# An LSTM recurrence in parallel segments: the order of the gate matmuls, of one wait and of one addition

### What does this kernel compute?

```python
xW = jnp.einsum('ntd,dg->ntg', x, Wx) + b          # x: 32 x 256 x 256
def step(carry, xw_t):
    prev_h, prev_c = carry
    a = xw_t + prev_h @ Wh
    i = jax.nn.sigmoid(a[:, :Hdim])
    f = jax.nn.sigmoid(a[:, Hdim:2 * Hdim])
    o = jax.nn.sigmoid(a[:, 2 * Hdim:3 * Hdim])
    g = jnp.tanh(a[:, 3 * Hdim:])
    next_c = f * prev_c + i * g
    next_h = o * jnp.tanh(next_c)
    return ((next_h, next_c), next_h)
c0 = jnp.zeros_like(h0)
_, hs = jax.lax.scan(step, (h0, c0), jnp.swapaxes(xW, 0, 1))
return x + jnp.swapaxes(hs, 0, 1)
```

### Which lines change?

TensorE finishes bank 0 through both blocks of h before it starts bank 1; the matmuls are the same. VectorE adds up c of block 0 before it multiplies i*g of block 1 (in all steps), and waits for the renewed `h_hat` before it makes float32 h, not between h and delta.

```diff
@@ -632,9 +632,9 @@
                     t = s.t
                     pe.wait_ge(s_hi[0], t)
                     recur(s, IFG0, 0)
-                    recur(s, IFG1, 0)
                     pe.wait_ge(s_hi[1], t)
                     recur(s, IFG0, 1).then_inc(s_ifg[0], 1)
+                    recur(s, IFG1, 0)
                     recur(s, IFG1, 1).then_inc(s_ifg[1], 1)
                     recur(s, O, 0)
                     recur(s, O, 1).then_inc(s_o, 1)
@@ -810,8 +810,8 @@
                     forget(0)
                     enter(0)
                     forget(1)
+                    next_c(0)
                     enter(1)
-                    next_c(0)
                     next_c(1)
                     if s is MAIN[-1]:
                         break
@@ -827,10 +827,10 @@
                         fresh_h(s, 0)
                         fresh_h(s, 1)
                     else:
+                        if s.hat_needed:
+                            dve.wait_ge(s_hat, s.hat_needed)
                         full_h(s, 0)
                         full_h(s, 1)
-                        if s.hat_needed:
-                            dve.wait_ge(s_hat, s.hat_needed)
                         delta_h(s, 0)
                         delta_h(s, 1)
                     if s.last and (s.place % DELTA_CHUNK == DELTA_CHUNK - 1 or s.place == SEG_LEN - 2):
```

### What did one profiled run look like?

One profiled execution on the slowest core, in us unless ns is written; L12 is line 12 of the kernel. 1 busy time (PEld: TensorE's weight loads), 2 busy tenths in 40 slices (PEclk: granted clock), 3 DMA queues, 4 the chain that ended last, 5 costly groups with the idle time before them and its releaser, 6 DMA issues.

```text
span 166.1 us, 6534 instructions; the slowest of 8 cores (162.7 to 166.1 us)
## 1 busy us (share of the span) xinstructions
PE 149.8 (90%) x2556; PEld 124.4 (75%) x2558; DVE 115.7 (70%) x585; ACT 93.7 (56%) x448; POOL 18.0 (11%) x35
## 2 busy tenths in 40 slices
PE   6179968889999999998999999999999999999970
PEld 2034635567788777798899999999999999999960
DVE  1149579998998977766855765756766776867775
ACT  3030768777778767756555655565565454454450
POOL 5055140000000000000000000000002112112111
PEclk9957999999999999999999999999999999999998
DMA  3889100000000000000000000000000010100110
GB/s 63 182 194 299 53 0 8 0 4 0 0 4 2 4 0 0 6 4 0 6 4 0 4 4 0 6 6 0 4 4 6 2 67 4 67 2 4 69 47 16
DMA packets 2485, 4.75 MB, mean 29 GB/s; under 512 B 528, under 2 KB 1040, under 8 KB 2448
## 3 DMA queue, kind: packets, MB, share of 16 engines
q1 hardware_dynamic: 2448, 4.27, 9.6%
HBM read 3.22 MB, written 1.05 MB: 26 GB/s over the span
## 4 chain that ended last, share of the span: by engine, by line
PE 60%; DVE 23%; ACT 9%; issue 8%; DVEq 0%
PE psum L618 24%; PE psum L537 17%; PE psum L606 11%; PE psum L530 7%; DVE prod L802 5%; DVE prod L797 4%; ACT tanh_c L475 4%; ACT sig_if L466 4%; DVE delta L763 3%; DVE h_f L752 3%; DVE c L808 2%; DVE xw_coarse L724 2%; PE psum L561 1%; DVE x_lo L729 1%; DVE h_hat L757 1%
## 5 line engine op out<-in xcount | busy, mean ns | idle before, releaser
L618 PE MATMUL psum<-h_hat,wh_hi 128*128 128x64 f16 x880 | 55.9, 193 | 1.2 <-DVE h_hat L757 1.1
L466 ACT ACTIVATE sig_if<-psum 128x128 f32<-128x128 f32 x110 | 30.9, 281 | 36.5 <-PE psum L618 36.2
L797 DVE TENSOR_TENSOR prod<-sig_if,c 128x64 f32<-128x64 f32 x110 | 24.6, 224 | 26.6 <-ACT sig_if L466 26.6
L618 PE MATMUL psum<-h_hat,wh_lo 128*128 128x64 f16 x576 | 42.4, 192 | 0.0
L618 PEld LDWEIGHTS psum<-h_hat,wh_hi 128*128 128x128 f16 x880 | 40.3, 97 | 2.6 <-DVE h_hat L757 2.0
L606 PE MATMUL psum<-xw_hi,eye_scaled 128*128 128x192 f32 (+1 forms) x108 | 34.9, 324 | 0.9 <-ACT tanh_g L468 0.9
L475 ACT ACTIVATE tanh_c<-c 128x64 f32<-128x64 f32 x110 | 22.2, 248 | 17.0 <-DVE c L808 17.0
L618 PEld LDWEIGHTS psum<-h_hat,wh_lo 128*128 128x128 f16 x576 | 31.0, 97 | 0.0
L606 PE MATMUL psum<-xw_lo,eye_scaled 128*128 128x192 f32 (+1 forms) x108 | 29.4, 273 | 0.0
L468 ACT ACTIVATE tanh_g<-psum 128x64 f32<-128x64 f32 x110 | 25.4, 231 | 0.0
L802 DVE TENSOR_TENSOR prod<-sig_if,tanh_g 128x64 f32<-128x64 f32 x110 | 24.1, 219 | 0.0
(11 more groups left out here) (83 smaller groups left out, 164.2 us busy)
## 6 DMA issues: line engine op xcount, KB each, us to landing
wx_raw<-Wx SPq DMA_DIRECT2D x2, 512.0 KB, 7.9
x_sb<-x SPq DMA_DIRECT2D x2, 512.0 KB, 7.9
wh_raw<-Wh SPq DMA_DIRECT2D x4, 256.0 KB, 9.6
y<-y_sb SPq DMA_DIRECT2D x3, 256.0 KB, 2.5
y<-y_sb SPq DMA_DIRECT2D x1, 128.0 KB, 1.9
y<-y_sb SPq DMA_DIRECT2D x2, 64.0 KB, 1.7
eye_sb<-eye SPq DMA_DIRECT2D x1, 64.0 KB, 9.3
bias_sb<-bias SPq DMA_DIRECT2D x1, 4.0 KB, 9.7
```

The costliest lines, as they stand in the source:

```text
L466: nc.scalar.activation(sig_if[:, m].rearrange("p f c -> p (f c)"), gate_psum(s, m)[:, 0:2 * COLS], ACT.Sigmoid, scale=unscale).then_inc(s_ ...
L618: done = nc.tensor.matmul(gate_psum(s, bank)[:, at * COLS:(at + 1) * COLS], weights[:, k, r], state[:, k, first:first + COLS], start=False ...
L797: nc.vector.tensor_tensor(prod[:, m, F], sig_if[:, m, F], c[:, m, state], ALU.mult).then_inc(s_prod[m], 1)
```

### How fast was the old version?

| what | value |
|---|---|
| time, median of 3 runs | 167.6 us (167.31 to 167.63) |
| profiled execution, its own time | 167.88 us |
| span in its trace, slowest core | 166.1 us (cores: 162.7 to 166.1 us) |
| mean granted TensorE clock of that core | 0.976 of full speed |
| busy: TensorE matmul, weight load | 149.8 us (90%), 124.4 us (75%) |
| busy: VectorE, ScalarE, GpSimd | 115.7 us (70%), 93.7 us (56%), 18.0 us (11%) |
| chain that ended last | TensorE 60%, VectorE 23%, ScalarE 9%, issue 8% |

### What did the forecast say?

In delta steps a loop through all three engines, 2.45 us round, was taken as the bound, no engine's total. 1.28 us (16 steps) + 0.57 us (19 steps) = 1.85 us slower: 169.4 us, between 168.3 and 170.5.

### What happened to the run time?

New time over old: 1.0142, so slower.

The changed kernel takes 169.86 us (169.46 to 170.04, 4 runs) against 167.45 us (4 runs of the kernel before): ratio 1.0142, 95% interval [1.0111, 1.0174]. It is 2.41 us slower.

A forecast was written before the change was run, and what follows sets the result against it.

The forecast's parts named there:

- The sum: Whole kernel: 0.08 us more in 16 delta steps, 0.03 in 19, together 1.85 us slower, 169.4 us.
- The direction: Whole kernel: expected slower, with chance 0.79, against same 0.08 and faster 0.13.
- the 16 without the h_hat wait: Delta steps with no wait for h_hat between h and delta: 0.08 us longer each, 1.28 us together.
- the 19 with it: Delta steps with the h_hat wait between float32 h and delta: 0.03 us longer each, 0.57 us together.
- The loop through block 1: Delta step, from i*g of block 1 to the first sigmoid: sigmoid at 98.52 us instead of 98.44.
- The later c: VectorE, block 1: c waits 0.28 us for its i*g, so it starts at 97.14 us instead of 96.99.
- The new matmul order: TensorE, delta steps: bank 0 needs six matmuls, not nine; sigmoid 0.28 us after block 1's three start; 0.07 us won.
- The h_hat wait: VectorE, 19 of 35 delta steps: moved ahead of float32 h it falls into idle time, saving 0.05 us each.
- The coarse steps: Steps before the delta steps: change taken as near zero, since TensorE has projections to fill its time.
- The way it might have been faster: VectorE: c of block 1 follows its i*g without waiting; some 3.4 us won, 164.2 us; chance of faster 0.13.

### Why was the prediction right, and where two of its steps were wrong?

**The main cause.** The order of the additions on VectorE made the kernel slower: c of block 0 ahead of i*g of block 1. Alone it takes the kernel from 167.63 to 171.45 us; put back in the changed kernel it takes 169.86 to 166.30 us. With it, i*g of block 1 and the c that needs it stand next to each other in VectorE's queue, and the c starts 0.25 us after its i*g, where two operations that don't need each other start 0.13 us apart. So c and h of block 1 come 0.11 us later in a step, the deltas of both blocks are queued behind them, and no engine gains from the earlier c of block 0, since bank 0 of the next step needs both blocks.

**The sum.** The prediction was 169.4 us, slower by 1.85, and 169.86 us was measured, slower by 2.41. The direction and the mechanism in most of the delta steps were right. That the size came out close is in part luck, since errors went opposite ways: the steps from 20 on lost 1.41 us instead of 1.85, and the coarse steps 1.12 us instead of none. Within the steps from 20 on it is the same: the 16 without the h_hat wait lost some 0.6 us and not 1.28, the 19 with it some 0.8 us and not 0.57.

**The loop through block 1: right.** The prediction followed one step from i*g of block 1 to the sigmoid and gave 0.08 us more for a step without the h_hat wait. Ten such steps took 24.51 us before and 25.22 after, 0.07 each. Its two terms were both a little too large. The later c costs 0.11 us a step and not 0.14 or 0.15 (25.63 us for ten with that order alone), since the dependent pair is 0.25 us apart and not the 0.28 that was taken from h and delta; between those two stands h of the other block, so their distance is two places in the queue and no measure of a dependence. The new matmul order wins 0.04 us and not 0.07 (24.09 us with that order alone). The prediction had counted that TensorE now waits for block 1 after three matmuls; by its own rows this left 0.06 us, and from the end of delta of block 1 to the sigmoid it took 0.35 us and not 0.33.

Five of the 16 steps did not fit: those from 20 to 25 became 0.17 us shorter together (14.20 to 14.03 us), where the forecast makes them 0.40 us longer. In most of them TensorE came to delta 0.34 us after it was done, so a later delta cost nothing and only the gain of the matmul order was left.

On pairs of VectorE instructions the Trainium skill, Perfetto Trace Analysis, section "Per-engine timelines", says that the record of a VectorE instruction runs until its write is acknowledged, and that the next instruction may begin its fetch when the one before has finished executing, which is earlier. The trace agrees: records of 0.22 us start 0.13 us apart where nothing depends, and 0.25 us apart where the second needs the first.

**The h_hat wait: wrong.** The prediction held that the wait, moved ahead of float32 h, falls into idle time and gives 0.05 us back in each of 19 steps. Moved alone it gave nothing: 167.68 us against 167.63. There are two reasons. First, two waits now stood ahead of h, and the one written later, for tanh of c, became an instruction of VectorE's sequencer. It has to pass after tanh is done, so h came 0.36 us after tanh's start and not 0.29: the 0.05 us saved between h and delta were paid there. (One of the steps became 0.27 us longer besides; why is not known.) Written behind the wait for tanh, the same wait for h_hat did fall into idle time: 166.73 us against 167.27, and the steps with it 2.45 us instead of 2.50. Second, in the new order of the additions there was nothing to win, since delta stands behind the late h of block 1 anyway: with that order alone a step with the wait between h and delta took 2.57 us and one without 2.56. So the 0.03 us that the sum has for each of these 19 steps came near the measured 0.04 (0.71 us in 16 steps) by luck: what hid the wait was the late h, not the wait's new place.

The Trainium skill, Perfetto Trace Analysis, section "Identifying Dependency Chains", says that instructions that wait on several engines may have EventSemaphore instructions with the further waits put ahead of them. The trace agrees (EVENT_SEMAPHORE of 21 ns on VectorE's sequencer, one in each of the 19 steps); which wait it is, and that the step goes from 2.50 to 2.45 us by it, the runs here show.

**The coarse steps: wrong.** The prediction took them as near zero, because TensorE has projections to fill its time. They cost 1.12 us, nearly half of the loss. In most of the steps from 1 to 15 TensorE did not set the pace. VectorE's own queue closes a loop too: f*c, c, a wait for tanh of c, the coarse h, then low weights and a projection copy, then the next f*c, 2.42 us in the round before. In the step followed, the sigmoid for that f*c had been done for 0.31 us when it started. With c of block 1 late, the coarse h of block 1 ended 0.12 us later in that queue, and the work behind it, 1.05 us in both kernels, began later: 2.54 us. That the additions' order is the cause is shown (12.54 and 22.71 us for steps 1 to 6 and 6 to 15 with it alone, 11.97 and 22.03 with the matmul order alone, 12.04 and 22.06 before). That it acts by VectorE's queue is read from the timelines, and the steps from 15 to 20 bear it out: there f*c itself waits 0.40 us for the sigmoid, the prediction's reason holds, and nothing was lost (13.36 and 13.35 us). No run took the side work away.

**The way it might have been faster: did not happen.** Had c of block 1 followed its i*g without a wait, 164.2 us were forecast. The c of block 1 starts 0.25 us after its i*g in the delta steps, so the wait is there. And even with the old order of the additions the other two parts give 166.30 us, since the h_hat wait as written gave nothing and the matmul order gave 1.5 us by stages (136.12 to 134.61 us), not 2.5.

### What carries over to other kernels?

In a recurrence over two halves, look for the half that ends last: starting the first half earlier is worth nothing where the next step needs both, and it has a cost where the second half loses the independent instruction that hid a dependent pair, because all that is queued behind it on that engine moves too. An engine that is not the busiest can still close a loop as long as the step, so check the round of each engine's queue before a stage is taken as bound by another. When an operation has two waits, write the one that ends last first, and look in the trace which of them became an instruction of its own.

### What did the runs show that was not expected?

Of two waits ahead of a VectorE operation, the order in which they are written decided 0.05 us a step: 40.00 us for 16 steps with the late wait written second ahead of delta, 40.42 with the late wait second ahead of h (0.27 of it in one step that is not explained), 39.27 with the late wait first. In these runs a wait cost nothing by standing in the queue; it cost time when it was the separate one and ended last.
